# A bias broadcast with a semaphore of its own, and a weight load moved behind x, in a two-layer mixer kernel on 8 cores

### What does this kernel compute?

```python
xn = layernorm(x)
# layer 0, first branch: linear attention
q, k, v = split(xn @ w_qkv.T);  q, k = elu(q) + 1, elu(k) + 1
s = (q @ (k.T v)) / (q . sum(k)) @ w_out.T + b_out
# layer 0, second branch
h = gamma1 * xn * rsqrt(mean(xn * xn) + eps)
q = h @ Wq + bq
k, v = split((h @ Wdown + bdown) @ Wup + bup)
att = softmax(q k^T / sqrt(8)) over the 16 heads of each token
x2 = xn + (att v) @ Wo + bo
gate = softmax(rmsnorm(x2) @ Wg + bg)
g = silu(x2 + sum_e gate_e * rmsnorm(x2) @ We[e])
x = x + s * g
# layer 1: causal softmax attention with LoRA and ALiBi, ternary-weight FFN
```

### What was edited?

`b_qkv` counts on a semaphore of its own, `bq_in`, so `wa_in` stands for three loads instead of four. The three instructions that build `b_tok` move out of the two folding functions into `token_bias()`, which waits for `bq_in`, and count on `bias_tok`. TensorE's token projections wait for the three folding steps alone; DVE's `token_qkv` and TensorE's `layer1_weights`, which overwrites a bank that the bias sum reads, wait for `bias_tok`. The load of the linear attention's weights moves from the end of ScalarE's queue to SyncE's, behind the second part of x and ahead of `w_b`.

```diff
@@ -230,10 +230,10 @@
 
 
         x_in = [sem(f"x_in{i}") for i in range(2)]
-        wa_in, lin_in, wb_in, wc_in, ops_in = sem("wa_in"), sem("lin_in"), sem("wb_in"), sem("wc_in"), sem("ops_in")
+        wa_in, bq_in, lin_in, wb_in, wc_in, ops_in = sem("wa_in"), sem("bq_in"), sem("lin_in"), sem("wb_in"), sem("wc_in"), sem("ops_in")
         set_ok, set_vg, bias_ok = sem("set_ok"), sem("set_vg"), sem("bias_ok")
 
-        prep_ps, prep_ok, gains_ok = sem("prep_ps"), sem("prep_ok"), sem("gains_ok")
+        prep_ps, prep_ok, bias_tok, gains_ok = sem("prep_ps"), sem("prep_ok"), sem("bias_tok"), sem("gains_ok")
         bns, bna, ve_ok, vr_ok, root = sem("bns"), sem("bna"), sem("ve_ok"), sem("vr_ok"), sem("root")
         nm_ok, nmr_ok, nmr1_ok = sem("nm_ok"), sem("nmr_ok"), sem("nmr1_ok")
         xs_ok, xs_T, xT_ok = sem("xs_ok"), sem("xs_T"), sem("xT_ok")
@@ -274,7 +274,7 @@
             "of_ps", "of_ok", "sp_ps", "sgy_ok", "y1_ok", "out_done"))
 
         scale = float(HD) ** -0.5
-        EARLY, LATE, L1W, OPS = 4, 2, 3, 4 + TP
+        EARLY, LATE, L1W, OPS = 3, 2, 3, 4 + TP
 
 
         GROUPS = [(0, 2), (2, NT)]
@@ -343,6 +343,7 @@
             sp.dma_start(x_sb[:, 0:first, :], x_d[:, 0:first, :]).then_inc(x_in[0], 16)
             sp.dma_start(down[:], a["down"]).then_inc(wa_in, 16)
             sp.dma_start(x_sb[:, first:NT, :], x_d[:, first:NT, :]).then_inc(x_in[1], 16)
+            sp.dma_start(w_a[:, A_LIN:A_WQ], a["w_a"][:, A_LIN:A_WQ]).then_inc(lin_in, 16)
             sp.wait_ge(wa_in, 16 * EARLY)
             sp.wait_ge(x_in[1], 16)
             sp.dma_start(w_b[:], a["w_b"]).then_inc(wb_in, 16)
@@ -464,15 +465,18 @@
                 g1 = cols[:, V_G1:V_G1 + 1]
                 nc.vector.tensor_copy(b_down_rep[:], down[:, 3 * D:3 * D + 1].broadcast_to([L, P])).then_inc(prep_ok, 1)
                 nc.vector.tensor_scalar(w_ffn[:, 0:D], w_a[:, A_WQ:A_WQ + D], g1, scale, ALU.mult, ALU.mult).then_inc(prep_ok, 1)
-                nc.vector.tensor_scalar(b_tok[:, 0:D], b_qkv[:, 0:D], scale, None, ALU.mult).then_inc(prep_ok, 1)
-                nc.vector.tensor_copy(b_tok[:, 3 * D:3 * D + E], b_qkv[:, 3 * D:3 * D + E]).then_inc(prep_ok, 1)
 
             def folded_weights():
                 g1 = cols[:, V_G1:V_G1 + 1]
                 v.wait_ge(prep_ps, 1)
                 nc.vector.tensor_scalar(w_ffn[:, D:3 * D], p_B[:, 0:2 * D], g1, None, ALU.mult).then_inc(prep_ok, 1)
+
+            def token_bias():
+                v.wait_ge(bq_in, 16)
+                nc.vector.tensor_scalar(b_tok[:, 0:D], b_qkv[:, 0:D], scale, None, ALU.mult).then_inc(bias_tok, 1)
+                nc.vector.tensor_copy(b_tok[:, 3 * D:3 * D + E], b_qkv[:, 3 * D:3 * D + E]).then_inc(bias_tok, 1)
                 v.wait_ge(prep_ps, 2)
-                nc.vector.tensor_tensor(b_tok[:, D:3 * D], p_F[:, 0:2 * D], b_qkv[:, D:3 * D], ALU.add).then_inc(prep_ok, 1)
+                nc.vector.tensor_tensor(b_tok[:, D:3 * D], p_F[:, 0:2 * D], b_qkv[:, D:3 * D], ALU.add).then_inc(bias_tok, 1)
 
             def elu(chunk):
 
@@ -531,6 +535,7 @@
             def token_qkv(t):
                 v.wait_ge(root, 2 * stats_group(t) + 2)
                 v.wait_ge(projB, t + 1)
+                v.wait_ge(bias_tok, 3)
                 need(v, p2_ok, 2 * (t - QKV_BUFS + 1))
                 nc.vector.scalar_tensor_tensor(qkv[:, t % QKV_BUFS, :], p_B[:, 0:3 * D], rms1[:, t:t + 1], b_tok[:, 0:3 * D],
                                                ALU.mult, ALU.add).then_inc(qkv_ok, 1)
@@ -789,6 +794,7 @@
             statistics(0)
             fold_weights()
             folded_weights()
+            token_bias()
             statistics(1)
             token_qkv(0)
             output_bias_parts()
@@ -1100,7 +1106,7 @@
 
             def project(t):
                 pe.wait_ge(xT_ok, t_group(t) + 1)
-                pe.wait_ge(prep_ok, 6)
+                pe.wait_ge(prep_ok, 3)
                 need(pe, qkv_ok, t)
                 need(pe, on_ok, t - 2)
                 nc.tensor.matmul(p_B[:, 0:3 * D], xT[:, rows_at(t)], w_ffn[:], start=True, stop=True).then_inc(projB, 1)
@@ -1111,6 +1117,7 @@
                 pe.wait_ge(xT_ok, len(T_GROUPS))
                 nc.tensor.matmul(p_X[:, 0:2], ones[:], asum[:], start=True, stop=True).then_inc(w1_ps, 1)
                 pe.wait_ge(wc_in, 16 * L1W)
+                pe.wait_ge(bias_tok, 3)
                 for n in range(3):
                     last = nc.tensor.matmul(p_F[:, n * D:(n + 1) * D], lora[:, 0, n * D:(n + 1) * D],
                                             lora[:, 1, n * D:(n + 1) * D], start=True, stop=True)
@@ -1550,8 +1557,7 @@
         def _(s):
             s.dma_start(w_a[:, A_WQ:A_COLS], a["w_a"][:, A_WQ:A_COLS]).then_inc(wa_in, 16)
             s.dma_start(w_a[:, A_IDENT:A_LIN], a["w_a"][:, A_IDENT:A_LIN]).then_inc(wa_in, 16)
-            s.dma_start(b_qkv[:], a["b_qkv"].partition_broadcast(P)).then_inc(wa_in, 16)
-            s.dma_start(w_a[:, A_LIN:A_WQ], a["w_a"][:, A_LIN:A_WQ]).then_inc(lin_in, 16)
+            s.dma_start(b_qkv[:], a["b_qkv"].partition_broadcast(P)).then_inc(bq_in, 16)
 
             def normalise(t):
                 s.wait_ge(nmr_ok, stats_group(t) + 1)
```

### Where does the old version spend its time?

The page is one execution under the profiler, slowest core; times in us unless marked ns, Lnnn a source line. Parts: engine busy times, 40 slices in busy tenths (PEclk is TensorE's granted clock), DMA queues, the critical chain, the costliest instruction groups (busy, mean ns, idle before and its releaser), DMA issues.

```text
span 176.5 us, 3624 instructions; the slowest of 8 cores (174.4 to 176.5 us)
## 1 busy us (share of the span) xinstructions
PE 145.3 (82%) x1101; PEld 99.6 (56%) x1101; DVE 135.4 (77%) x390; ACT 91.8 (52%) x275; POOL 80.1 (45%) x63
## 2 busy tenths in 40 slices
PE   0085999999999999997963983979789989899981
PEld 0032877787695858573722631326556665777870
DVE  2277356899998989898899979496989998786122
ACT  2106334415265664773676374445656986347740
POOL 8409974596998999899573102001010110000000
PEclk9999999999999999999998589555999999999997
DMA  4849900000000000002101762000002403000000
GB/s 95 147 118 254 189 7 0 0 4 0 0 2 0 4 0 0 19 8 56 59 30 64 192 138 71 1 0 4 1 0 93 128 11 114 30 1 5 4 19 15
DMA packets 8133, 8.30 MB, mean 47 GB/s; under 512 B 4237, under 2 KB 6990, under 8 KB 8102
## 3 DMA queue, kind: packets, MB, share of 16 engines
q1 hardware_dynamic: 7538, 7.50, 16.6%
q10 hardware_dynamic: 576, 0.56, 2.3%
HBM read 6.51 MB, written 1.51 MB: 45 GB/s over the span
## 4 chain that ended last, share of the span: by engine, by line
PE 38%; POOL 21%; DVE 20%; issue 12%; DMA 5%; ACT 2%; ACTq 1%; SPq 0%; DVEq 0%; POOLq 0%
POOL prod L1942 10%; POOL prod L1933 8%; PE p_S L1237 6%; PE p_M L1145 4%; DMA b_qkv<-in_b_qkv 4%; PE p_C L1160 4%; PE p_M L1266 3%; PE p_M L1263 3%; PE p_F L1285 2%; DVE m L732 2%; PE p_S L1058 2%; DVE p_B L563 2%; DVE prod L729 2%; POOL rms L1948 2%; PE p_C L1295 1%
## 5 line engine op out<-in xcount | busy, mean ns | idle before, releaser
L1933 POOL TENSOR_TENSOR prod<-qkv 128x1024 f32<-128x1024 f32 x16 | 30.7, 1944 | 5.8 <-DVE qkv L535 5.8
L1942 POOL TENSOR_TENSOR prod<-att,qkv 128x1024 f32<-128x1024 f32 x16 | 31.4, 1978 | 1.1 <-ACT att L1600 1.1
L1160 PE MATMUL p_C<-prod,w_a 128*128 128x256 f32 x128 | 30.8, 393 | 0.0
L1160 PEld LDWEIGHTS p_C<-prod,w_a 128*128 128x128 f32 x128 | 24.7, 199 | 3.2
L1701 ACT ACTIVATE prod<-p_M 128x386 f32<-128x386 f32 (+1 forms) x42 | 21.2, 536 | 10.1 <-PE p_M L1266 8.7
L729 DVE CUSTOM_DVE_ANT_0 prod<-p_S,masks 128x512 f32<-128x512 f32 x32 | 21.0, 688 | 5.1 <-PE p_S L1237 4.9
L1237 PE MATMUL p_S<-ka,qa 75*128 75x512 bf16 x48 | 19.4, 418 | 4.9 <-DVE m L729 3.4
L1658 ACT ACTIVATE em<-p_M,ge 128x128 f32<-128x128 f32 x64 | 18.5, 502 | 2.7 <-issue 2.5
L563 DVE TENSOR_REDUCE p_B<-prod 128x64 f32<-128x1024 f32 x16 | 19.1, 1215 | 0.0
L1145 PE MATMUL p_M<-w_b,x_T 128*128 128x512 f32 x32 | 18.7, 714 | 0.0
L1266 PE MATMUL p_M<-qa,ka 78*128 78x128 bf16 (+5 forms) x168 | 15.6, 221 | 0.3 <-ACT prod L1701 0.2
(11 more groups left out here) (211 smaller groups left out, 278.1 us busy)
## 6 DMA issues: line engine op xcount, KB each, us to landing
ka<-split_k SPq DMA_DIRECT2D x24, 96.0 KB
w_c<-in_w_c SPq DMA_DIRECT2D x1, 768.0 KB
split_k<-parts_k SPq DMA_DIRECT2D x6, 128.0 KB, 1.7
w_b<-in_w_b SPq DMA_DIRECT2D x1, 644.0 KB
split_q<-parts_q SPq DMA_DIRECT2D x18, 32.0 KB, 1.9
qa<-split_q SPq DMA_DIRECT2D x2, 288.0 KB
x_sb<-in_x SPq DMA_DIRECT2D x1, 384.0 KB, 8.2
b_ffn<-in_b_ffn SPq DMA_DIRECT2D x1, 320.0 KB
```

The source lines that it names most:

```text
L1160: last = nc.tensor.matmul(c_sc.rearrange("p (h g) -> p h g", g=H), ident, products[:, d], start=(d == 0), stop=(d == HD - 1))
L1933: nc.gpsimd.tensor_tensor(dst[:, :, d, :], q[:, :, d].unsqueeze(3).broadcast_to([P, H, HD // 2, H]), k[:, d, :].unsqueeze(1).broadcast_to( ...
L1942: nc.gpsimd.tensor_tensor(prod[:, t % 2, 1, part * HALF:(part + 1) * HALF].rearrange("p (h d g) -> p h g d", g=H, d=HD), w.unsqueeze(3).br ...
```

### What were the times without the change?

| | |
|---|---|
| time, median of 3 (lowest to highest) | 178.11 us (178.10 to 178.33) |
| the profiled execution: its own time | 178.24 us |
| its slowest core's span (all cores) | 176.5 us (174.4 to 176.5) |
| PE busy | 145.3 us (82%) |
| DVE busy | 135.4 us (77%) |
| ACT busy | 91.8 us (52%) |
| POOL (GpSimd) busy | 80.1 us (45%) |
| chain that ended last | PE 38%, POOL 21%, DVE 20%, issue 12%, DMA 5% |
| in that chain, DMA b_qkv<-in_b_qkv | 4% |

### What was expected?

The prediction took the start to be bound by loads, then by VectorE's order. A gain of 1.3 us at the statistics, less 0.2 lost on the way, made 178.11 - 1.1 = 177.0 us, range 176.2 to 177.9.

### Did it help?

Run time went down by 0.57%.

| | before | after |
|---|---|---|
| time, median (lowest to highest), 19 runs each | 178.11 us (177.39 to 178.68) | 177.06 us (175.98 to 178.15) |
| ratio of the times | | 0.9943, 95% interval 0.9926 to 0.9960 |
| the profiled execution: its own time | 178.24 us | 176.68 us |
| its slowest core's span (all cores) | 176.5 us (174.4 to 176.5) | 174.9 us (171.1 to 174.9) |
| PE / DVE busy on that core | 145.3 / 135.4 us | 145.8 / 135.9 us |

The kernel became 0.57% faster, 1.05 us. The engines do nearly the same work; it starts earlier.

What follows compares the result with a forecast made beforehand.

Steps and rivals of the forecast that it cites:

- The semaphore's share: At DVE's statistics of tiles 2 to 7: with x unchanged they start at 10.0 instead of 10.9, a gain of 0.9 us.
- The weight load's share: At x's landing: without the 192 KB of linear weights beside it, x lands 0.5 us earlier, raising the gain to 1.3.
- upper limit of 1.7 us for both: At the start of the statistics: 1.7 us is the most that can be gained, where b_qkv binds again.
- a long GpSimd chain: Behind the statistics: GpSimd's roots, then its products at 15.71 us; nothing else there waits for a load, so most gain survives.
- The late b_row: Behind w_b, holding DVE until 15.10 us: may gain less than x, but GpSimd's 1.10 us idle absorbs that.
- the 1.10 us that the prediction had found free: GpSimd's idle time before the weighted products at 24.57 us, said to absorb a smaller gain of w_b and b_row.
- The 0.2 us lost on the way: Between the start and the kernel's end: 0.2 us taken off the 1.3 us gain, most of which should reach the end.

Runs made afterwards that it cites:

- the semaphore alone: The changed kernel with the load of the linear attention's weights back at the end of ScalarE's queue: 177.54 us, ratio 0.9948 (0.9923 to 0.9973).

### Why was the prediction right, and which step of it was not?

The forecast was 177.0 us (range 176.2 to 177.9), 1.1 below the kernel before; 177.06 was measured (178.11 before, ratio 0.9943, 0.9926 to 0.9960).

**The main cause: DVE takes the statistics of tiles 2 to 7 when x lands, and no longer behind a bias sum that waited for b_qkv.** With the whole change in place but idle fills on DVE that put only those statistics back to 10.77 us, the time was 178.48 us (ratio 1.0013, 0.9995 to 1.0031): all of the gain was gone. So the earlier fold and projection, which that run had too, gain nothing by themselves. With the fold held until b_qkv as before, but the statistics at 9.38 us, it was 176.80 us (0.9918, 0.9904 to 0.9933): all of the gain was there. That second run is less clean, since TensorE's 16 passes that sum tile 0's scores began 0.63 us later in it and made that up by taking 0.61 us less; whether the early fold is worth something once the statistics are early stays open.

**The semaphore's share: the size fitted, in part by luck.** The prediction took 0.9 us from it, the time between x's landing at 10.0 and the statistics' start at 10.9 on the slowest core. As a mean over the eight cores that wait was only 10.61 - 9.99 = 0.62 us, and on one core (core 4, statistics at 9.93) there was none. With the semaphore alone the mean start moved by 10.61 - 9.74 = 0.87 us, 0.19 of it because x landed earlier in that execution, and the time was 177.54 against 178.30 us (0.9948, 0.9923 to 0.9973).

**The weight load's share: about right at the start, not resolved in the time.** The prediction had x land 0.5 us earlier without those 192 KB beside it, for 0.4 more. From the semaphore alone to the whole change x landed 9.80 - 9.33 = 0.47 us earlier, and the statistics started 0.46 earlier. Moved alone, the load let x in at 9.26 us, 0.73 earlier than in the kernel before, but the time stayed (178.34 against 178.30 us, ratio 1.0004, 0.9989 to 1.0019), since DVE came to the statistics no earlier than 10.48. Whether it adds to the semaphore's gain in time lies within the intervals. Single executions place x to some 0.2 us, so of the 1.33 us at the statistics the split is known only roughly: 0.87 and 0.46 by the run with the semaphore alone, 0.62 and 0.66 by the wait and by x in the kernel before and the one after; the prediction's 0.9 and 0.4 add up to the same. Its upper limit of 1.7 us for both (by its own figures 10.9 - 9.1 = 1.8) wasn't reached: the bias sums ended at 8.55 us on the slowest core, 0.87 before x. The Trainium skill, DMA: Bandwidth & Descriptors, section "Queues, rings and completion order", says that SyncE's and ScalarE's queues each own a ring on the same 16 DMA engines, and that each engine takes turns between them packet by packet; by that rule the weights, in the other queue, took turns with x before, and behind x in x's own queue they do not. That x landed 0.47 us earlier in the one comparison and 0.73 in the other agrees with it.

**Where the path goes behind the statistics: wrong.** The prediction followed it through GpSimd's second root, which ended at 15.74 us, into GpSimd's products, and spoke of a long GpSimd chain. In the kernel before already the chain ran through the *first* root (12.86 us), the shift (14.26) and ScalarE's normalising (14.50) to TensorE's transposes. After the change those are GpSimd's 1.33 us at 11.37, its 0.21 at 12.77 and ScalarE's 0.50 at 13.01; then TensorE works until the sums of the scores and the linear projections are through. TensorE's order shows that GpSimd's start is slack there: TensorE, without idle time, comes to the sums of tile 0's scores at 16.50 us as a mean, and the first product, begun at 14.08 and 1.91 long, has been done since 15.99. GpSimd also waits 2.9 to 4.4 us for tile 2's qkv on every core of every kernel looked at. Only from tile 3's products on (41.98 us before, 40.52 after, on the slowest cores) is the chain GpSimd's, as the prediction said, for more than 40 us. The sum came out right in spite of the wrong path, which is luck, because both legs begin at the same statistics and moved by the same amount.

**The late b_row: right that it is absorbed, wrong by what.** b_row is the short row that DVE splits into the bias parts, between the qkv of tile 0 and of tile 1. The prediction feared that w_b and b_row, loaded behind x, would gain less than x; in a second profiled execution of the changed kernel DVE got to the bias parts at 14.52 instead of 15.22 us as a mean, as much earlier as x (0.70 against 0.66). But qkv of tile 1 is late on six of eight cores there, and GpSimd waits 1.45 or 2.34 us for it (before the change it was five of eight, 1.45 each), more than the 1.10 us that the prediction had found free on one core. With b_row loaded ahead of the wait for x that wait was gone, yet tile 3's products started no earlier (39.95 against 39.84 us). What absorbs it is TensorE, which is the later one anyhow: on the slowest core after the change, where the wait was 2.34 us, tile 1's first product was done at 22.29 and TensorE, never idle, came to it at 24.08.

**The 0.2 us lost on the way: not found.** The mean over the cores moved by 1.33 us at the statistics and by 1.45 at DVE's last sum. The slowest core's span went from 176.5 to 174.9 in one execution and 175.3 in another, and the time by 1.05 and 1.10 us in two comparisons. Whether anything of the 0.2 that the prediction took off was lost can't be told: the difference is within what single executions scatter (the changed kernel's own runs lie between 175.98 and 178.15 us), and no step was shown to lose it.

### What carries over to other kernels?

A semaphore shared by several loads makes every reader wait for the slowest of them; look for the reader that needs least of it, and then for what stands behind that reader in its engine's order, since here that is where the time was. An earlier landing pays only if the engine that takes the data is free: here the load moved alone gave nothing, and the semaphore had to go first. Before you call a chain behind the change GpSimd's, look whether GpSimd is idle a little later (here 2.9 to 4.4 us before tile 2); if it is, the path runs elsewhere, and the chain that ended last says where.

### What did the runs show of the hardware?

**A tiny DVE operation can take over six times as long beside GpSimd.** The subtraction of one row of 128 numbers took 0.29 us where GpSimd had not begun its products, and 1.92 us in the kernel after, from 16.26 to 18.18, beside GpSimd's second product (16.13 to 18.04). The same operation on the next row took 0.28 us there at 18.80, with GpSimd idle. The lines below are from the run with b_row loaded ahead of the wait for x (core 0), which had it done before the products, though beside GpSimd's second root (12.89 to 14.21):

```profile
12.89 1.32 POOL L1928 TENSOR_TENSOR rms<-vr,half 128x6 f32<-128x6 f32 x1
12.93 0.29 DVE L512 TENSOR_TENSOR b_rest<-b_row,b_parts 1x128 f32<-1x128 f32 x1
```

The Trainium skill, SBUF — State Buffer, section "SBUF: two separate sides", says that VectorE and GpSimd share a port pair as an exclusive lock, also for a VectorE operation with two inputs in SBUF against a GpSimd one that reads SBUF, and that the later one blocks. For the products the trace agrees: the subtraction ended 0.14 us after the product. For the small root it doesn't: that one reads two inputs in SBUF too, and on all eight cores of that run the subtraction beside it took 0.28 or 0.29 us. What sets the two apart wasn't tested.

**TensorE's first long stage differs by up to 1.5 us from core to core.** From the first of the 16 passes that sum tile 0's scores to the next product of TensorE it took 3.62 to 5.14 us on the eight cores with the change (mean 4.50), and 3.47 to 4.46 (mean 3.89) with the fold held until b_qkv, where TensorE had a projection at 12.7 us on one core instead of standing idle until 13.6. Within the stage the passes come in two lengths, for the same shape:

```profile
L1169 PE MATMUL p_C<-prod,w_a x16: 379/379/635, 17.5 to 21.6; 128*128 128x256 f32 x16
```

(the run with the fold held, minimum, median and maximum in ns; 379 to 634 with the change). The granted clock in the rows of that stretch is 1.00 throughout, so they don't show a switch. The passes do: with the change, on core 2, those up to 18.3 us take 634 ns and follow one another about every 0.43 us, those from 19 us on take 379 ns and follow about every 0.22 us. The factor of two in their spacing is that of the two levels, 1.2 and 2.4 GHz; that the clock is the reason is inferred from it. The Trainium skill, TensorE: Matmul & The Clock Gate, section "What's actually happening", says that the lower level is the default and that activity releases the array from it; the shorter stage behind an earlier start of work agrees, but no run changed that start alone. It may be why the run with the fold held came out at 176.80 us, but the intervals don't separate it from the change.
